# A decoder layer on eight cores: the second batch's keys are projected next to the first batch's, from the same landed chunk

## The chip, the cores and the metric

The kernel runs on one Trainium2 chip, on eight cores, with one program for all. Each core takes two of the sixteen batches and shares nothing with the others. A core has a matrix engine (PE, with its weight loads shown as PEld), a vector engine (DVE), an activation engine (ACT), a general engine (POOL) and a queue engine that issues transfers (SP). Each engine runs its own instruction list in order and waits on semaphores. The metric is the device time of one launch, in microseconds (us), which the slowest core sets.

## The reference

One decoder layer in fp32, for each batch of 128 tokens by 256 features:

```python
x = x + attn(layernorm(x), W_qkv, W_out, s)      # 32 query heads, 8 key/value heads of 64, rope, mask, sink
x = x + xattn(layernorm(x), ctx, Wq, w_kc_q, w_kc_kv, W_qr, W_kr, Wo)   # 16 heads over a latent context
x = x + ffn(layernorm(x), router_w, norm_w, gate_w, up_w, down_w)       # 8 experts, the best 2 weighed
# inside attn:
q, k, v = split(x @ W_qkv)                        # 2048, 512 and 512 columns
q, k = rope(q), rope(k)
w = softmax(concat(mask(q @ k.T / 8), s))[..., :-1]
return (w @ v) @ W_out
```

## The kernel before

Tokens lie on the 128 partitions. W_qkv is cut into six chunks of 512 columns, in the order k, q0, q1, q2, q3, v; each is 512 KB and lands in one of six `stage` buffers. A chunk holds two halves of 128 input features, so a projection is one multiplication by each half (a matmul of 128 rows into 512 columns), summed in a PSUM bank of `proj_ps`.

The two batches of a core are projected in different ways. The first batch's six projections read the chunk from `stage` as it landed, in plain fp32, as soon as it is there. The second batch's read a split copy: ACT rounds the chunk to a high half (`big_w_hi`, type fp32r), DVE subtracts and leaves the low half (`big_w_lo`; for two chunks POOL makes the high half), the tokens are split in the same way (`xn_t_hi`, `xn_t_lo`), and three fp32r products per half of the chunk (high by high, high by low, low by high) give the result: six matmuls. `split(k)` is that work on chunk k, `take_tokens(b)` that on the tokens of batch b, and `turn_norm(b)` is the transposition of the tokens on PE ahead of it.

After a projection come four steps, named for what they do: ACT copies the columns that rope leaves alone (`take_plain`), DVE multiplies the others by cosine and sine (`rotate`), DVE or POOL adds the two products (`add_rotated`, into a `roped` buffer), PE transposes the result (`turn_qk`), and ACT copies it to `k_t` or `q_t` (`take_qk`). Then follow the attention units 0 to 7, four of each batch: `scores(n)` on PE, `peaks(n)` on DVE (mask and row maximum), `exponentials(n)` on ACT, `inverse_sums(n)` on DVE, `normalise(n)` on POOL, `turn_weights(n)` and `weigh_values(n)` on PE, `project_out(n)` on PE. Units 8 to 11 are the cross attention. Work on the cross attention's folded weights (`fold_...`) is strewn in between.

The order of work is written out by hand: each engine has one list of calls, and what an engine does next is the next call of its list, even when it must wait. Two more lists by hand, `TURNS` and `BANKS`, say which of two PSUM banks each transposition and each projection takes, in turn; a new user waits for the one before the last in the list. Semaphores count: `projected` counts projections, `rot_done` and `roped_done` the rope steps, `qk_turned` the transpositions, so that their order is part of every wait.

## Time and profile before

| what | value |
|---|---|
| time, median of 3 runs | 141.97 us (141.45 to 142.67) |
| time of the profiled execution | 143.19 us |
| its span, from the first to the last instruction of the slowest core (core 5) | 141.5 us |
| spans of the eight cores | 138.2 to 141.5 us |
| busy: PE / DVE / ACT / POOL | 91% / 71% / 67% / 46% of the span |

The profile is of one execution, on its slowest core. The time of a launch is 1.69 us longer than the span of that core in this execution. Busy shares are means over a program with stages that have different limits: the share of a stage is read from the windows view, and what ends a wait from the timeline of one engine, where a bracket behind a row gives the idle time before it and its releaser.

### The profile page before, as it was taken

To read this page: it belongs to the slowest core of one execution; us is meant where nothing else is said; L and a number is where in the kernel's file an instruction comes from. 1 tells how busy PE (TensorE), PEld (TensorE's weight loads), DVE (VectorE), ACT (ScalarE), POOL (GpSimd) and SP (SyncE) were. 2 spreads that over 40 slices of the span, in tenths; PEclk is the share of its full clock that TensorE was granted. 3 is DMA by queue.
4 is the path that set the end of the run, shared out by engine and by line. 5 is a ranking of instruction groups with operands and counts; after the bars stand their busy time and mean duration, and the time that the engine had idled before them with its cause. 6 is when DMAs were issued, how large, how long until landed. Compare 5 with 4: busy or idle time off the path is not lost.

```text
span 141.5 us, 2997 instructions; the slowest of 8 cores (138.2 to 141.5 us)
## 1 busy us (share of the span) xinstructions
PE 128.6 (91%) x938; PEld 93.7 (66%) x938; DVE 100.6 (71%) x429; ACT 95.1 (67%) x298; POOL 65.6 (46%) x91
## 2 busy tenths in 40 slices
PE   0279989999999979999999999999999999999992
PEld 0123355487689667786968696774979756798782
DVE  0827489999697984646699260874984979799771
ACT  4115556999979488969969699689466577325330
POOL 4002240342999954995958699922305040600000
PEclk9999999999999999999999999999999999999999
DMA  4899999990099967999100000000000000000011
GB/s 113 141 274 306 289 245 268 285 330 35 0 250 310 385 248 229 237 272 392 65 0 5 0 0 5 0 2 0 5 2 0 0 0 0 5 2 0 0 37 37
DMA packets 6351, 16.89 MB, mean 119 GB/s; under 512 B 1472, under 2 KB 3136, under 8 KB 5952
## 3 DMA queue, kind: packets, MB, share of 16 engines
q1 hardware_dynamic: 6048, 16.54, 40.1%
q10 hardware_dynamic: 288, 0.16, 0.4%
q8 instruction: 7, 0.11, 0.3%
q14 instruction: 8, 0.07, 0.1%
HBM read 16.44 MB, written 0.26 MB: 118 GB/s over the span
## 4 chain that ended last, share of the span: by engine, by line
PE 53%; DVE 22%; POOL 6%; DMA 6%; ACT 5%; issue 5%; SPq 1%; DVEq 0%; ACTq 0%; POOLq 0%
PE turn_ps L422 9%; PE score_ps L506 6%; DMA stage<-in_wqkv 6%; PE pair_ps L550 6%; DVE probs L1002 5%; PE pair_ps L429 5%; PE proj_ps L471 4%; PE pair_ps L441 4%; PE pair_ps L431 4%; PE proj_ps L654 4%; PE proj_ps L639 3%; POOL wout_lo L1557 3%; DVE big_w_lo L948 2%; ACT probs L1331 2%; PE proj_ps L617 2%
## 5 line engine op out<-in xcount | busy, mean ns | idle before, releaser
L1331 ACT ACTIVATE probs<-probs,neg_peak 128x129 f32<-128x129 f32 (+1 forms) x96 | 37.3, 395 | 0.9 <-DVE neg_peak L1002 0.9
L1536 POOL TENSOR_TENSOR probs<-probs,inv_sum 128x1024 f32<-128x1024 f32 (+2 forms) x16 | 23.0, 1445 | 25.6 <-DVE inv_sum L1020 25.6
L1331 ACT ACTIVATION_READ_ACCUMULATOR probs<-probs,neg_peak 128x1 f32 x96 | 18.5, 193 | 0.0
L1002 DVE CUSTOM_DVE_ANT_0 probs<-score_ps,mask_sb,probs 128x128 f32<-128x128 f32 x64 | 18.2, 346 | 0.0
L1557 POOL TENSOR_TENSOR big_w_lo<-stage,big_w_hi 128x256 fp32r<-128x256 f32 x24 | 16.7, 737 | 2.9 <-ACT big_w_hi L1266 2.9
L422 PE MATMUL turn_ps<-ident_sb,probs 128*128 128x128 f32 x112 | 16.6, 278 | 1.5 <-ACT q_t L1303 0.7
L471 PE MATMUL proj_ps<-stage,xn_whole 128*128 128x512 f32 x24 | 15.2, 759 | 2.5 <-DMA stage<-in_wqkv 2.5
L422 PEld LDWEIGHTS turn_ps<-ident_sb,probs 128*128 128x128 f32 x112 | 12.5, 141 | 7.1 <-issue 3.1
L506 PEld LDWEIGHTS score_ps<-k_t,q_t 64*128 64x128 f32 x192 | 11.6, 187 | 3.6 <-issue 2.0
L506 PE MATMUL score_ps<-k_t,q_t 64*128 64x128 f32 x192 | 13.9, 285 | 0.0
L1266 ACT ACTIVATE big_w_hi<-stage 128x1024 fp32r<-128x1024 f32 x10 | 10.3, 1052 | 4.1 <-DMA stage<-in_wqkv 4.1
L1557 POOL TENSOR_TENSOR wout_lo<-stage,wout_hi 128x256 fp32r<-128x256 f32 x16 | 12.2, 796 | 1.7 <-ACT wout_hi L1266 1.7
L948 DVE TENSOR_TENSOR head_out_lo<-pair_ps,head_out_hi 128x512 fp32r<-128x512 f32 x12 | 8.2, 685 | 6.5 <-ACT head_out_hi L1356 6.5
L948 DVE TENSOR_TENSOR big_w_lo<-stage,big_w_hi 128x1024 fp32r<-128x1024 f32 x6 | 8.3, 1389 | 3.2 <-ACT big_w_hi L1266 3.2
L1356 ACT ACTIVATE head_out_hi<-pair_ps 128x512 fp32r<-128x512 f32 x12 | 7.1, 594 | 5.0 <-PE pair_ps L550 5.0
L471 PEld LDWEIGHTS proj_ps<-stage,xn_whole 128*128 128x128 f32 x24 | 4.9, 233 | 8.1 <-issue 3.5
L971 DVE SCALAR_TENSOR_TENSOR rot<-proj_ps,ln_also,rope_sb 128x256 f32<-128x256 f32 x16 | 7.0, 477 | 4.0 <-ACT roped L1292 4.0
L1350 ACT ACTIVATE probs_t<-turn_ps 128x512 f32<-128x512 f32 x11 | 6.6, 596 | 3.7 <-PE turn_ps L422 3.7
L429 PE MATMUL pair_ps<-wout_hi,head_out_hi 128*128 128x256 f32 x32 | 8.6, 302 | 0.0
L550 PE MATMUL pair_ps<-probs_t,v_n 128*64 128x512 f32 x32 | 8.6, 614 | 0.0
L1546 POOL TENSOR_TENSOR roped<-rot 128x128 f32<-128x128 f32 x12 | 5.3, 458 | 6.6 <-DVE rot L971 6.6
L422 PEld LDWEIGHTS turn_ps<-ident_sb,roped 128*128 128x128 f32 x40 | 4.5, 143 | 5.4 <-DVE roped L982 2.6
(154 smaller groups left out, 300.7 us busy)
## 6 DMA issues: line engine op xcount, KB each, us to landing
stage<-in_experts SPq DMA_DIRECT2D x6, 512.0 KB, 12.6
stage<-in_wqkv SPq DMA_DIRECT2D x5, 512.0 KB, 11.6
stage<-in_wout SPq DMA_DIRECT2D x4, 512.0 KB, 10.2
wq_sb<-in_wq SPq DMA_DIRECT2D x2, 1024.0 KB, 7.7
wo_sb<-in_wo_t SPq DMA_DIRECT2D x1, 2048.0 KB, 13.6
wkcq_sb<-in_wkcq_t SPq DMA_DIRECT2D x2, 384.0 KB, 10.9
wkcq_sb<-in_wkcq_t SPq DMA_DIRECT2D x6, 128.0 KB, 11.0
stage<-in_wqkv SPq DMA_DIRECT2D x2, 256.0 KB, 7.0
```

The source lines that it names most:

```text
L422: return nc.tensor.transpose(dst, src, ident_sb[:])
L429: nc.tensor.matmul(ps, left[0], right[0], start=start and i == 0, stop=False)
L471: last = nc.tensor.matmul(proj_bank("proj", b, seq)[:], xn_whole[:, c, :], chunk[:, c, :], start=c == 0, stop=c == DC - 1)
L506: last = nc.tensor.matmul(score_ps[j][:, m * P:(m + 1) * P], queries_of(n)[rows_j, m, :], k_t[b][rows_j, u, :], start=True, stop=True)
L550: last = nc.tensor.matmul(pv_ps[j * HD:(j + 1) * HD, :], values, probs_t[j][:], start=True, stop=True)
L948: return nc.vector.tensor_tensor(dst, whole, hi.bitcast(F32), ALU.subtract)
L1002: last = nc.vector.tensor_tensor_reduce(out=rows[buf][:, h, 1:P + 1], in0=score_ps[half][:, i * P:(i + 1) * P], in1=(mask_sb if masked els ...
L1266: nc.scalar.activation(split_place(k)[0], place, ACT.Copy).then_inc(w_hi, 1)
L1331: last = nc.scalar.activation(rows[buf][:, h, 0:count], rows[buf][:, h, 1:1 + count], ACT.Exp, bias=neg_peak[:, buf, h:h + 1], scale=-1.0, ...
L1356: nc.scalar.activation(flat(head_out[n % 2][0]), pv_ps, ACT.Copy).then_inc(o_hi, 1)
L1536: last = nc.gpsimd.tensor_tensor(probs[n % 4][:, part, :], probs[n % 4][:, part, :], inv_sum[:, n % 4, part][:, :, None].to_broadcast([P, ...
L1557: last = nc.gpsimd.tensor_tensor(lo[:, cols], landing(k)[0][:, cols], hi[:, cols].bitcast(F32), ALU.subtract)
```

## The change

`turn_norm(1)`, the transposition of the second batch's tokens, moves to the front of PE's list, between the two matmuls of the first batch's key projection. ACT then writes a plain copy of these tokens (`xn_second`, in the place of the unused high half of chunk 0) and at once their high half; DVE makes their low half. The second batch's key projection follows the first batch's, from the same chunk in `stage`, as two plain fp32 matmuls. Its rope steps follow on ACT and DVE (the sum, which was POOL's, is DVE's now), its transposition on PE comes behind that of q0, and ACT's copy to `k_t` behind that of q0. Chunk 0 is not split any more. The lists `TURNS` and `BANKS`, the choice of `roped` buffers and the counts in the waits follow the new order. Core of the diff:

```diff
-ROPE_BUF = {"k": 0, "q0": 1, "q1": 2, "q2": 0, "q3": 2}
+PROJ_ORDER = [(0, "k"), (1, "k")] + [(b, what) for b in range(2) for what in PROJ if what != "k"]
+ROPE_ORDER = [item for item in PROJ_ORDER if item[1] != "v"]
+QK_ORDER = [(0, "k"), (0, "q0"), (1, "k")] + [item for item in ROPE_ORDER[3:]]
+ROPE_BUF = dict(zip(ROPE_ORDER, [0, 1, 2, 0, 1, 2, 0, 2, 0, 2]))
...
-TURNS = [("ln", 0), ("k", 0), ("q0", 0), ("q1", 0), ("ln", 1), ("q2", 0), ("q3", 0), ("p0", 0), ("p1", 0),
+TURNS = [("ln", 0), ("ln", 1), ("k", 0), ("q0", 0), ("k", 1), ("q1", 0), ("q2", 0), ("q3", 0), ("p0", 0), ("p1", 0),
...
 # SP: the reload of stage 0 waits for the second batch's keys, no more for a split
-                    sp.wait_ge(*split_lo(k - NSTAGE))
+                    if k > NSTAGE:
+                        sp.wait_ge(*split_lo(k - NSTAGE))
                     if k - NSTAGE < NPROJ:
-                        sp.wait_ge(projected, k - NSTAGE + 1)
+                        sp.wait_ge(projected, projected_at(0 if k > NSTAGE else 1, PROJ[k - NSTAGE]))
...
 # PE: in project(b, what)
-                if b == 0:
+                if b == 0 or seq == 0:
                     pe.wait_ge(xn_t_ready, 1)
+                    if b:
+                        pe.wait_ge(whole_ready, 1)
...
-            project(0, "k")
+            project(0, "k", lambda: turn_norm(1))
+            project(1, "k")
             project(0, "q0")
             turn_qk(0, "k")
             project(0, "q1")
             turn_qk(0, "q0")
+            turn_qk(1, "k")
             project(0, "q2", lambda: scores(0))
             turn_qk(0, "q1")
             project(0, "q3")
             scores(1)
-            turn_norm(1)
             turn_qk(0, "q2")
             project(0, "v")
             fold_queries(0)
             scores(2)
             turn_qk(0, "q3")
-            project(1, "k")
             turn_weights(0)
...
             turn_weights(1, [("b", 0)])
-            turn_qk(1, "k")
             turn_qk(1, "q0")
...
 # DVE
-            split(0)
+            take_tokens(1)
             rotate(0, "k")
             add_rotated(0, "k")
+            rotate(1, "k")
+            add_rotated(1, "k")
             rotate(0, "q0")
...
             peaks(1, middle=[lambda: inverse_sums(0)])
-            take_tokens(1)
             split(3)
             split(4)
             peaks(2)
             inverse_sums(1)
-            rotate(1, "k")
             take_weights(0, both=True)
...
 # ACT
+                    if k == 1:
+                        nc.scalar.activation(flat(xn_whole[1]), norm_bank(k), ACT.Copy).then_inc(whole_ready, 1)
...
             take_tokens(0)
-            split(0)
+            take_tokens(1)
             take_plain(0, "k")
+            take_plain(1, "k")
             split(1)
             take_plain(0, "q0")
             take_qk(0, "k")
             split(2)
             take_plain(0, "q1")
             take_qk(0, "q0")
+            take_qk(1, "k")
             split(3)
...
-            take_tokens(1)
             take_qk(0, "q2")
...
-            exponentials(2, nothing, lambda: take_plain(1, "k"))
+            exponentials(2, nothing)
...
             def third_unit():
-                take_qk(1, "k")
                 take_qk(1, "q0")
...
 # POOL
             normalise(1)
-            add_rotated(1, "k")
             split(SPLIT_OUT)
```

Where the instructions stand now, first on PE, at the program's start. `stage0` is the key chunk, `stage1` that of q0, `xn_whole` and `xn_second` are the tokens of the first and of the second batch. Before, from the first matmul on:

```order
L471 MATMUL proj_ps0<-stage0,xn_whole 128x512 [waits ld_first_half,xn_t_ready]
L471 MATMUL proj_ps0<-stage0,xn_whole 128x512 [waits ld_stage0]
L471 MATMUL proj_ps1<-stage1,xn_whole 128x512 [waits ld_stage1,xn_t_ready]
L471 MATMUL proj_ps1<-stage1,xn_whole 128x512
L422 MATMUL turn_ps1<-ident_sb,roped0 128x128 [waits roped_done]
L422 MATMUL turn_ps1<-ident_sb,roped0 128x128 x3
L471 MATMUL proj_ps0<-stage2,xn_whole 128x512 [waits ld_stage2,xn_t_ready,rot_done]
L471 MATMUL proj_ps0<-stage2,xn_whole 128x512
L422 MATMUL turn_ps0<-ident_sb,roped1 128x128 [waits xn_t_ready,roped_done]
L422 MATMUL turn_ps0<-ident_sb,roped1 128x128 x3
L471 MATMUL proj_ps1<-stage3,xn_whole 128x512 [waits ld_stage3,xn_t_ready,rot_done]
L506 MATMUL score_ps0<-k_t0,q_t0 128x128 [waits k_ready,q_ready]
```

The same place in the changed kernel, up to the projection of q0 (`stage1`), and then from the transposition of q0 (`roped2`) to the scores:

```order
L495 MATMUL proj_ps0<-stage0,xn_whole 128x512 [waits ld_first_half,xn_t_ready]
L444 MATMUL turn_ps1<-ident_sb,xn 128x128 [waits xn_ready,ld_stage0]
L495 MATMUL proj_ps0<-stage0,xn_whole 128x512
L495 MATMUL proj_ps1<-stage0,xn_second_57 128x512 [waits ld_first_half,whole_ready,xn_t_ready]
L495 MATMUL proj_ps1<-stage0,xn_second_57 128x512 [waits ld_stage0]
L495 MATMUL proj_ps0<-stage1,xn_whole 128x512 [waits ld_stage1,xn_t_ready,rot_done]
...
L444 MATMUL turn_ps1<-ident_sb,roped2 128x128 [waits xn_t_ready,roped_done]
L444 MATMUL turn_ps1<-ident_sb,roped2 128x128 x3
L444 MATMUL turn_ps0<-ident_sb,roped1 128x128 [waits k_ready,roped_done]
L444 MATMUL turn_ps0<-ident_sb,roped1 128x128 x3
L495 MATMUL proj_ps0<-stage3,xn_whole 128x512 [waits ld_stage3,xn_t_ready,rot_done]
L530 MATMUL score_ps0<-k_t0,q_t0 128x128 [waits k_ready,q_ready]
```

Two transpositions of tokens and two matmuls of the second batch's keys now stand between the landing of chunk 0 and the projection of q0, and the transposition of these keys (four instructions on `roped1`) ahead of the first scores.

On DVE, the same stretch. `rot` holds the two products of rope, `roped` their sum. Before:

```order
L948 TENSOR_TENSOR big_w_lo<-stage0,big_w_hi 128x1024 [waits w_hi]
L971 SCALAR_TENSOR_TENSOR rot0<-proj_ps0,ln_rs0,rope_sb 128x256 [waits plain_out,ld_rope]
...
L982 TENSOR_TENSOR roped0<-rot0 128x8x16 [waits rot_done]
...
L971 SCALAR_TENSOR_TENSOR rot1<-proj_ps1,ln_also0,rope_sb 128x256 [waits plain_out]
...
L982 TENSOR_TENSOR roped1<-rot1 128x8x16 [waits rot_done]
...
L948 TENSOR_TENSOR big_w_lo<-stage1,big_w_hi 128x1024 [waits w_hi]
```

In the changed kernel:

```order
L971 TENSOR_TENSOR xn_t1_lo<-turn_ps1,xn_t1_hi 128x256 [waits xn_t_hi]
L994 SCALAR_TENSOR_TENSOR rot0<-proj_ps0,ln_rs0,rope_sb 128x256 [waits plain_out,ld_rope]
...
L1005 TENSOR_TENSOR roped0<-rot0 128x8x16 [waits rot_done]
...
L994 SCALAR_TENSOR_TENSOR rot1<-proj_ps1,ln_rs0,rope_sb 128x256 [waits plain_out]
...
L1005 TENSOR_TENSOR roped1<-rot1 128x8x16 [waits rot_done]
...
L994 SCALAR_TENSOR_TENSOR rot0<-proj_ps0,ln_also0,rope_sb 128x256 [waits roped_done,plain_out]
...
L1005 TENSOR_TENSOR roped2<-rot0 128x8x16 [waits rot_done]
...
L971 TENSOR_TENSOR big_w_lo<-stage1,big_w_hi 128x1024 [waits w_hi]
```

The split of chunk 0 is gone from there, and the rope steps of the second batch's keys stand ahead of those of q0.

On ACT, from the high half of the first chunk of W_out to unit 3 (`probs3`). Before:

```order
L1331 ACTIVATE probs2,row_sum<-probs2,neg_peak 128x129
L1292 ACTIVATE roped0<-proj_ps0,ln_rs0 128x16x16 [waits qk_turned,scale_ready,projected]
L1331 ACTIVATE probs2,row_sum<-probs2,neg_peak 128x129 x2
...
L1360 ACTIVATE fold_g1<-pair_ps 128x512 [waits fold_g_done]
L1292 ACTIVATE roped1<-proj_ps1,ln_also0 128x16x16 [waits qk_turned,scale_ready,projected]
...
L1331 ACTIVATE probs3,row_sum<-probs3,neg_peak 128x129 x3
L1298 ACTIVATE k_t1<-turn_ps1 128x512 [waits qk_turned]
L1303 ACTIVATE q_t0<-turn_ps0 128x512 [waits scored,qk_turned]
L1292 ACTIVATE roped2<-proj_ps1,ln_also0 128x16x16 [waits qk_turned,scale_ready,projected]
```

In the changed kernel:

```order
L1354 ACTIVATE probs2,row_sum<-probs2,neg_peak 128x129 x3
L1383 ACTIVATE fold_g1<-pair_ps 128x512 [waits fold_g_done]
L1315 ACTIVATE roped0<-proj_ps1,ln_also0 128x16x16 [waits qk_turned,scale_ready,projected]
...
L1354 ACTIVATE probs3,row_sum<-probs3,neg_peak 128x129 x3
L1326 ACTIVATE q_t0<-turn_ps0 128x512 [waits scored,qk_turned]
L1315 ACTIVATE roped2<-proj_ps1,ln_also0 128x16x16 [waits qk_turned,scale_ready,projected]
```

The second batch's keys are gone from there with two instructions: the copy of their plain columns, inside unit 2's exponentials, and the copy to `k_t1`, inside unit 3's.

## Rows read from the trace of the kernel before

**Rows 1.** Windows, core 5: length, busy (count) of PE, PEld, DVE, ACT, POOL, clock, DMA, GB/s:

```profile
21.00:34.30 13.30, 12.99 (x112) 8.68 (x113) 13.22 (x66) 11.75 (x46) 2.77 (x3) 1.00 0.84 247
34.30:52.20 17.90, 16.88 (x144) 12.67 (x140) 15.37 (x56) 14.67 (x51) 16.31 (x21) 1.00 0.70 235
52.20:108.60 56.40, 56.36 (x460) 43.56 (x461) 36.48 (x174) 45.60 (x149) 36.91 (x49) 1.00 0.25 76
```

**Rows 2.** Timeline of PE, core 5 (start, length, line, tiles, count, [idle before <- releaser]):

```profile
52.24 0.66 PE L422 MATMUL turn_ps<-ident_sb,probs 128*128 128x128 f32 x4 [0.72 <-ACT q_t L1303]
```

**Rows 3.** Spans of two cores:

```profile
core 1: 139.5 us, clock 1.000
...
core 5: 141.5 us, clock 1.000
```

**Rows 4.** Timeline of PE, core 1, two places:

```profile
9.83 4.96 PE L471 MATMUL proj_ps<-stage,xn_whole 128*128 128x512 f32 x6 [0.59 <-DMA stage<-in_wqkv]
...
18.24 1.16 PE L506 MATMUL score_ps<-k_t,q_t 64*128 64x128 f32 x16
```

**Rows 5.** Timeline of PE, core 5, from the first projection on:

```profile
6.97 2.04 PE L471 MATMUL proj_ps<-stage,xn_whole 128*128 128x512 f32 x2 [1.44 <-DMA stage<-in_wqkv]
10.06 5.33 PE L471 MATMUL proj_ps<-stage,xn_whole 128*128 128x512 f32 x6 [1.04 <-DMA stage<-in_wqkv]
15.23 0.60 PE L422 MATMUL turn_ps<-ident_sb,roped 128*128 128x128 f32 x4
15.67 1.88 PE L471 MATMUL proj_ps<-stage,xn_whole 128*128 128x512 f32 x4
18.24 0.66 PE L422 MATMUL turn_ps<-ident_sb,roped 128*128 128x128 f32 x4 [0.69 <-DVE roped L982]
...
19.69 1.16 PE L506 MATMUL score_ps<-k_t,q_t 64*128 64x128 f32 x16
...
31.26 0.72 PE L429 MATMUL proj_ps<-big_w_hi,xn_t_hi 128*128 128x512 f32 x2
31.82 0.63 PE L437 MATMUL proj_ps<-big_w_lo,xn_t_hi 128*128 128x512 f32 x2
32.29 0.62 PE L441 MATMUL proj_ps<-big_w_hi,xn_t_lo 128*128 128x512 f32 x2
```

**Rows 6.** Timeline of DVE, core 5:

```profile
13.66 0.53 DVE L982 TENSOR_TENSOR roped<-rot 128x128 f32<-128x128 f32 x2
...
16.85 1.33 DVE L982 TENSOR_TENSOR roped<-rot 128x128 f32<-128x128 f32 x2
...
21.01 0.06 DVE L999 MEMSET gate_keeper<- 128x1 f32 x1 [0.38 <-PE score_ps L506]
...
23.24 1.22 DVE L948 TENSOR_TENSOR big_w_lo<-stage,big_w_hi 128x1024 fp32r<-128x1024 f32 x1
...
28.78 0.42 DVE L948 TENSOR_TENSOR xn_t_lo<-turn_ps,xn_t_hi 128x256 fp32r<-128x256 f32 x1
...
29.12 1.71 DVE L948 TENSOR_TENSOR big_w_lo<-stage,big_w_hi 128x1024 fp32r<-128x1024 f32 x1
...
38.49 1.76 DVE L948 TENSOR_TENSOR big_w_lo<-stage,big_w_hi 128x1024 fp32r<-128x1024 f32 x1
```

**Rows 7.** Timeline of POOL, core 5:

```profile
16.93 1.10 POOL L1564 CAST big_w_hi<-stage 128x1024 fp32r<-128x1024 f32 x1 [2.85 <-DMA stage<-in_wqkv]
18.93 1.29 POOL L1564 CAST big_w_hi<-stage 128x1024 fp32r<-128x1024 f32 x1 [0.89 <-DMA stage<-in_wqkv]
...
27.85 1.90 POOL L1536 TENSOR_TENSOR probs<-probs,inv_sum 128x1024 f32<-128x1024 f32 x1 [0.33 <-DVE inv_sum L1020]
```

**Rows 8.** Timeline of ACT, core 5:

```profile
34.04 0.47 ACT L1292 ACTIVATE roped<-proj_ps,ln_rs 128x256 f32<-128x256 f32 x1
...
43.10 0.57 ACT L1298 ACTIVATE k_t<-turn_ps 128x512 f32<-128x512 f32 x1
```

**Rows 9.** Timeline of SP, core 5, one transfer's issue:

```profile
17.44 0.51 SPq L365 DMA_DIRECT2D stage<-in_wout  x1
```

More of the change, by code:

```diff
@@ L50, with projected_at, rope_at, turned_at @@
 NPROJ, NROPE = len(PROJ), len(ROPED)
-ROPE_BUF = {"k": 0, "q0": 1, "q1": 2, "q2": 0, "q3": 2}
-ROPE_BEFORE = {"k": 3 - NROPE, "q0": 1 - NROPE, "q1": 4 - NROPE, "q2": 0, "q3": 2}
+PROJ_ORDER = [(0, "k"), (1, "k")] + [(b, what) for b in range(2) for what in PROJ if what != "k"]
+ROPE_ORDER = [item for item in PROJ_ORDER if item[1] != "v"]
+QK_ORDER = [(0, "k"), (0, "q0"), (1, "k")] + [item for item in ROPE_ORDER[3:]]
+ROPE_BUF = dict(zip(ROPE_ORDER, [0, 1, 2, 0, 1, 2, 0, 2, 0, 2]))
+def projected_at(b, what):
+    return PROJ_ORDER.index((b, what)) + 1
+def rope_at(b, what):
+    return ROPE_ORDER.index((b, what))
+def turned_at(b, what):
+    return QK_ORDER.index((b, what)) + 1
+def turned_before(b, what):
+    earlier = [item for item in ROPE_ORDER[:rope_at(b, what)] if ROPE_BUF[item] == ROPE_BUF[b, what]]
+    return turned_at(*earlier[-1]) if earlier else 0
 SPLIT_OUT, SPLIT_FFN, NSPLIT = 6, 10, 16
@@ L70 @@
          ("p0", 11), ("p1", 11), ("h", 0), ("h", 1), ("h", 2), ("h", 3)]
-BANKS = [("proj", 0, s) for s in range(6)] + [
-    ("proj", 1, 0), ("proj", 1, 1), ("b", 0), ("proj", 1, 2), ("b", 1),
+BANKS = [("proj", 0, 0), ("proj", 1, 0)] + [("proj", 0, s) for s in range(1, 6)] + [
[1 row of a table added]
     ("at", 0), ("proj", 1, 3), ("at", 1), ("proj", 1, 4), ("a", 0), ("proj", 1, 5), ("at", 2), ("a", 1), ("at", 3),
@@ L250, in split_hi @@
                 return w_hi_pool, POOL_HI.index(k) + 1
-            return w_hi, k + 1 - sum(p < k for p in POOL_HI)
+            return w_hi, k - sum(p < k for p in POOL_HI)
         def split_lo(k):
             if k < SPLIT_OUT:
-                return qkv_lo, k + 1
+                return qkv_lo, k
             return (wout_lo, k - SPLIT_OUT + 1) if k < SPLIT_FFN else (expert_lo, k - SPLIT_FFN + 1)
@@ L294, in wait_proj_bank @@
             elif kind == "proj":
-                pe.wait_ge(rot_done, NROPE * BANKS[i][1] + which + 1)
+                pe.wait_ge(rot_done, rope_at(BANKS[i][1], PROJ[which]) + 1)
             else:
@@ L399, in _ @@
                 load_chunk(SPLIT_OUT + k, wout[:, k])
-            sp.wait_ge(projected, NPROJ + PROJ.index("q0") + 1)
+            sp.wait_ge(projected, projected_at(1, "q0"))
             sp.dma_start(wq_sb[:, 0:8], wq[:, 0:8]).then_inc(ld_wq[0], 16)
@@ L405, in _ @@
             load_expert(0)
-            sp.wait_ge(projected, NPROJ + PROJ.index("q2") + 1)
+            sp.wait_ge(projected, projected_at(1, "q2"))
             sp.dma_start(wq_sb[:, 8:16], wq[:, 8:16]).then_inc(ld_wq[1], 16)
@@ L470, in project @@
                             between()
-                        last = nc.tensor.matmul(proj_bank("proj", b, seq)[:], xn_whole[:, c, :], chunk[:, c, :],
+                        last = nc.tensor.matmul(proj_bank("proj", b, seq)[:], xn_whole[b][:, c, :], chunk[:, c, :],
                                                 start=c == 0, stop=c == DC - 1)
@@ L963, in rotate @@
             def rotate(b, what):
-                r, seq = ROPED.index(what), PROJ.index(what)
-                i = b * NROPE + r
+                seq = PROJ.index(what)
+                i = rope_at(b, what)
                 src = proj_bank("proj", b, seq)[:].rearrange("p (h t a d) -> p h t a d", t=2, a=2, d=16)[:, :, :, 0, :]
@@ L976, in add_rotated @@
             def add_rotated(b, what):
-                i = b * NROPE + ROPED.index(what)
+                i = rope_at(b, what)
                 dve.wait_ge(rot_done, i + 1)
-                dst = roped[ROPE_BUF[what]][:].rearrange("p h (t a) d -> p h t a d", a=2)[:, :, :, 0, :]
+                dst = roped[ROPE_BUF[b, what]][:].rearrange("p h (t a) d -> p h t a d", a=2)[:, :, :, 0, :]
                 for t in range(2):
@@ L1279, in take_plain @@
                 seq = PROJ.index(what)
-                act.wait_ge(projected, b * NPROJ + seq + 1)
+                act.wait_ge(projected, projected_at(b, what))
                 act.wait_ge(scale_ready, 1)
@@ L1294, in take_qk @@
             def take_qk(b, what):
-                act.wait_ge(qk_turned, b * NROPE + ROPED.index(what) + 1)
+                act.wait_ge(qk_turned, turned_at(b, what))
                 ps = turn_bank(what, b)
```

25 lines of the change are left out of this document (12 added, 13 removed), and 3 rows, old and new, of tables (BANKS, TURNS).

## The prediction

> **What bounds the kernel now.** I read the windows view first [rows 1]. In its third row, 52.2 to 108.6 us, PE is busy 56.36 of 56.40 us: nothing but PE counts there, and the end follows from the instant at which PE enters that stretch. In its first row, 21.0 to 34.3 us, DVE is busy 13.22 of 13.30 us (PE 12.99): DVE has no room there either. Between the two no engine is full. PE then enters the third stretch after a wait of 0.72 us for ACT's copy of unit 5's queries [rows 2]: a chain through ACT and DVE, not PE, sets the entry. Last, the cores: from the first scores to the end core 5 takes 141.5 - 19.69 = 121.8 us, core 1 139.5 - 18.24 = 121.3 us [rows 3 to 5]. The cores differ in when they come to their first scores, and behind these they are alike. So two questions make the sum: how much later do the first scores come, and how much of that is given back before 52.24 us?
>
> **Ahead of the first scores: PE.** A plain fp32 matmul of half a chunk stands as two records in the trace. On core 5 six of them run from 10.06 until the transposition at 15.23, 0.86 us apiece; the four from 15.67 on take 1.88 us, about 0.43 apiece [rows 5]. The granted clock prints 1.00 everywhere, but half the pace means the lower of the clock's two levels, 1.2 instead of 2.4 GHz; it rose at about 15.2 us, after PE had worked since 10.06 without a gap. PE starts there at the same landing in the changed kernel and has no gap either, so I leave the rise where it is. Until 15.2 us then fit the two token transpositions (0.43 us, twice the 0.11 apiece of the four at 15.23) and 5.5 of ten records (two of k, four of the new keys, four of q0); 4.5 records at 0.43 remain: q0 is done at 17.1 instead of 15.2 us, +1.9. From there k transposed (0.44), q1 (1.75), q0 transposed (0.44), the new keys transposed (0.44) and half of q2 (0.95) lead to scores at 21.1 instead of 19.69 us. That is +1.45 and not more, since core 5 loses a wait of 0.69 us for q0's rope [rows 5]. Core 1 had no such wait between its places [rows 4]: there the new work costs its price at the higher level, 0.43 + 4 x 0.43 + 0.44 = about 2.5 us.
>
> **Ahead of the first scores: DVE against POOL.** That wait of 0.69 us came from q0's rope sum on DVE: 1.33 us instead of 0.53, under POOL's cast of chunk 4 from 16.93 on [rows 6, 7]. In the changed kernel core 5 has the new keys projected at 15.4; ACT's copy (0.47) and the rotation (0.88) bring their sum to 17.0 us, under the same cast, so it ends at about 18.4; q0's rotation follows, its sum starts at 19.25, under the cast of chunk 5 from 18.93 on [rows 7], and ends at 20.3. PE wants it at 19.3. That is 1.0 us, and core 5 too is at +2.5. Bounds: +1.45 without such meetings, +2.5 with them or on a core like core 1. I take **+2.3**, near the upper end, since what core 1 shows has no luck in it.
>
> **Given back: DVE, nothing.** DVE's full stretch begins at 21.01 us with the peaks of unit 0, behind a wait for the scores [rows 6], so it passes the delay on. It loses the low half of the second batch's tokens, 0.34 us from 28.78 to 29.12. But the split behind it takes 1.71 instead of the 1.22 us of the one at 23.24 [rows 6], while POOL's normalisation runs until 29.75 us [rows 7]; begun 0.34 earlier it would wait 0.34 longer. So I count zero, and -0.34 as the other bound. The Trainium skill ("SBUF — State Buffer", "Who interferes with whom") has a rule on this: a DVE instruction with both inputs in SBUF and a GpSimd instruction that reads SBUF exclude each other, and the second waits for the whole of the first. By that rule the gain is zero and the sum below stays; by busy time alone it would be 0.34 lower. The split's two lengths agree with the rule.
>
> Chunk 0's own split (about 1.2 us on DVE, 1.05 on ACT) lay in idle time at the start, ahead of any wait that ends last: zero. The rope steps moved to DVE are in the sum above, by the instants.
>
> **Given back: ACT, 0.84 us.** In unit 2's exponentials the copy of the keys' plain columns (34.04, 0.36 us of ACT's time) and in unit 3's the copy to `k_t` (43.10, 0.48) disappear [rows 8]. Both lie on the chain to 52.24: exponentials of unit 2, plain columns of q0, rotation, split of chunk 5, peaks of unit 3, its exponentials, plain columns of q1, rotation, peaks of unit 4, its exponentials, copy of the queries. One more link may give: the split of chunk 5 takes 1.76 instead of 1.22 us [rows 6], under POOL's split of W_out, which now starts 0.87 us sooner after the normalisation, its rope sum of the keys being gone. Between 0 and -0.54; I take -0.3. ACT, DVE: **-1.15** together.
>
> **PE and the queues.** PE loses six fp32r matmuls (31.26 to 32.75 [rows 5], 1.49 us) and two transpositions of 0.44 us behind the first scores. That is worth nothing as long as the DVE stretch and the chain end last, since PE has 1.0 us of idle time between 34.3 and 52.2 us already [rows 1]. SP reloads `stage0` once the new keys are projected, about 15.5 us; it comes to that issue at 17.44 [rows 9], behind earlier transfers: zero, and 1 us late on a transfer that is read 15 us later if that cover were gone. The later loads wait for projections that move by less than the rest.
>
> **Sum.** +2.3 - 1.15 = +1.15 us on the profiled execution: 143.19 to 144.3. The three runs' median lies 1.22 us under that execution, so I forecast 141.97 + 1.15 = **143.1 us**. With the bounds above the change is 1.45 - 0.34 - 0.84 - 0.54 = -0.3 to 2.5 - 0.84 = +1.7 us; with the spread of the runs I put the forecast's own range at 142.5 to 143.9.
>
> **Rivals.** *PE is the bound all along.* In the stretch from 21.0 PE is busy 12.99 of 13.30 us; if the DVE stretch bends and the chain does not decide, only PE's own work counts: four records more (1.71) and 1.49 less, +0.2 us, and on core 5 0.69 us of waiting less. That gives 141.5 to 142.3, say 142.0. For it stands PE's share in that row, against it DVE's, which is higher, and the wait at 52.24 that PE has today. *The clock rises sooner.* PE's front has more work in one piece. Each us by which the level rises sooner gives back half a us; 3 us sooner, together with the first rival, would give 142.0 - 1.5 = 140.5. Against it: the work before 15.2 is without a gap today already, and core 1, whose six records from 9.83 took 4.96 us, rose little sooner [rows 4]. *Slower: q0's rope sum under POOL's cast of chunk 5, on any core.* Where nothing of the kind happened before, a cast of about 1.1 us [rows 7] can hold that sum back, and PE stands in order behind it with the transposition, the keys and the scores. It decides once the cast begins ahead of the sum and ends later than q1's projection, that is when chunk 5 lands between about 18 and 19 us. The price is up to 1.05 us on top of 2.5: 2.5 + 1.05 - 1.15 = +2.4, 144.4; less where the meeting is partial. For it stands core 5's row, against it that chunk 5's landing varies from core to core and the slowest core alone counts.
>
> **How the numbers follow.** The forecast has 0.60, PE as the bound 0.18, the sooner clock 0.05, the held sum 0.17. The range leaves out the sooner clock and the outer parts of the rest: 141.9 to 144.4 us. About 1% (1.4 us) is what a measurement of this kernel can tell from no change: the limits are 140.55 and 143.39. Some 0.22 of the forecast's 0.60 lies above the upper one, and the held sum with it: slower 0.39, faster 0.05, within 1% 0.56.
>
> **What would show it.** In the changed kernel's profile: 11 to 12.2 us from the landing of chunk 0's second half to the first scores, instead of 9.6; matmul records of 0.86 us apiece through most of the new keys; rope sums of the keys or of q0 above 1 us where a cast runs; DVE without a gap from the peaks of unit 0 to the reciprocal of unit 1, with a split behind the peaks of unit 1 that has grown to about 2 us; PE still waiting for ACT's copy of queries where it enters its full stretch, about 1.1 us later. The prediction is wrong if the first scores come less than 1.4 us later, or if DVE shows gaps in that stretch, so that PE leads.

## The result and the profile after

The changed kernel takes 143.78 us (median of 4 runs, 143.49 to 144.27) against 142.18 us of the kernel before beside it: ratio 1.0121, 95% interval 1.0065 to 1.0176. Timed again in the last experiment it gave 1.0141 (1.0088 to 1.0194). The forecast was 143.1 us, range 141.9 to 144.4. Comparisons leave out runs in which cores were held at a lower granted clock or which lay over 1.5% above the fastest of their kernel; all runs with all edits together were such runs, and the profiled executions of the late turn and of the kernel before with filler and early router too.

Two places show the loss. The first is the spread of the cores. Two lines of the list of cores in the changed kernel's profiled execution (143.62 us), answering to [rows 3]:

```profile
core 2: 141.9 us, clock 0.998
...
core 7: 137.8 us, clock 1.000
```

Core 2 decides. The second place is the way to the first scores. Timeline of PE on core 2 (start, length, line, tiles, count, [idle before <- releaser]), answering to [rows 5]; L495 is the plain projection, `xn_second` the second batch's tokens, L530 the scores:

```profile
6.05 2.07 PE L495 MATMUL proj_ps<-stage,xn_whole 128*128 128x512 f32 x2 [0.47 <-ACT xn_whole L1292]
9.73 0.69 PE L444 MATMUL turn_ps<-ident_sb,xn 128*128 128x128 f32 x2 [1.60 <-DMA stage<-in_wqkv]
10.21 1.91 PE L495 MATMUL proj_ps<-stage,xn_whole 128*128 128x512 f32 x2
11.91 3.49 PE L495 MATMUL proj_ps<-stage,xn_second 128*128 128x512 f32 x4
15.24 1.88 PE L495 MATMUL proj_ps<-stage,xn_whole 128*128 128x512 f32 x4
...
21.00 1.16 PE L530 MATMUL score_ps<-k_t,q_t 64*128 64x128 f32 x16
```

The same stretch on core 7, the quickest:

```profile
7.80 0.63 PE L444 MATMUL turn_ps<-ident_sb,xn 128*128 128x128 f32 x2
8.22 1.20 PE L495 MATMUL proj_ps<-stage,xn_whole 128*128 128x512 f32 x2
9.26 1.88 PE L495 MATMUL proj_ps<-stage,xn_second 128*128 128x512 f32 x4
10.97 1.98 PE L495 MATMUL proj_ps<-stage,xn_whole 128*128 128x512 f32 x4
...
16.84 1.16 PE L530 MATMUL score_ps<-k_t,q_t 64*128 64x128 f32 x16
```

On core 2 the four records of the new keys take 3.49 us, 0.86 apiece, the lower clock level; on core 7 they take 1.88, 0.43 apiece. By this pace the rise came at about 15 us on core 2 and at 8.6 on core 7 (an estimate: so many records at 0.86 us, and the rest at 0.43, as fill the row). The same reckoning on all eight cores gives 8.6 to 15.1 us, 11.2 on the mean; for the kernel before it gives 11.4 to 15.2 us, 13.9 on the mean. What PE did before differs: core 7 goes from the first half of the chunk to the transpositions without a gap, core 2 waits 1.60 us for the second half. The other cores don't keep this order: core 4 has no gap there and rises at 11.3 us, core 5 waits 0.43 us and rises at 10.4. From the start of the transpositions to the first scores core 2 needs 11.27 us, core 7 9.04; the mean of the eight cores is 10.0. The kernel before needed 8.7 from its first matmul by the second half.

Behind the first scores the cores are alike again, 120.8 to 121.0 us to the end (before 121.2 to 121.8). Windows of core 2, answering to [rows 1] (length, busy of PE, PEld, DVE, ACT, POOL, clock, DMA share, GB/s), and PE's entry into its full stretch, answering to [rows 2]:

```profile
23.00:36.50 13.50, 12.29 (x127) 8.31 (x126) 13.47 (x63) 12.37 (x50) 3.61 (x4) 1.00 0.78 213
36.50:54.00 17.50, 16.22 (x124) 12.36 (x124) 14.29 (x55) 13.88 (x47) 15.74 (x19) 1.00 0.79 245
54.00:110.00 56.00, 55.99 (x457) 42.97 (x457) 35.47 (x171) 45.62 (x150) 36.67 (x48) 1.00 0.23 75
```

```profile
52.71 0.66 PE L444 MATMUL turn_ps<-ident_sb,probs 128*128 128x128 f32 x4 [0.78 <-ACT q_t L1326]
```

DVE is full in the first window (13.47 of 13.50 us), PE in the third (55.99 of 56.00), and PE still enters it behind ACT's copy of the queries. It does so on all eight cores now (0.77 to 0.80 us); in the kernel before it did on cores 3, 4, 5 and 7 only (0.72 to 0.74 us), and on the other four PE came there without a wait. Timeline of DVE on core 2, first its full stretch, answering to [rows 6], then the router's weights (first and last, L1091 and L971) and the copy behind them (L1074):

```profile
22.33 0.06 DVE L1022 MEMSET gate_keeper<- 128x1 f32 x1 [0.81 <-PE score_ps L530]
...
30.10 3.18 DVE L971 TENSOR_TENSOR big_w_lo<-stage,big_w_hi 128x1024 fp32r<-128x1024 f32 x2
...
35.39 0.19 DVE L1043 RECIPROCAL inv_sum<-row_sum 128x8 f32<-128x8 f32 x1
...
45.58 1.63 DVE L1091 TENSOR_SCALAR router_f<-router_sb,norm_sb 128x8 f32<-128x8 f32 x2
...
47.66 0.66 DVE L971 TENSOR_TENSOR router_both<-router_f,router_both 128x16 fp32r<-128x16 f32 x1
48.24 0.68 DVE L1074 COPY fold_b<-proj_ps 128x512 f32<-128x512 f32 x1
```

From the first scores (21.00) to the reciprocal at 35.39 it is 14.39 us, and the pair of splits at 30.10 takes 3.18 us. In the kernel before, core 5 (first scores at 19.69):

```profile
29.12 2.85 DVE L948 TENSOR_TENSOR big_w_lo<-stage,big_w_hi 128x1024 fp32r<-128x1024 f32 x2
...
34.08 0.19 DVE L1020 RECIPROCAL inv_sum<-row_sum 128x8 f32<-128x8 f32 x1
```

It was 14.39 us there too (within 0.01 us on all cores of both kernels), and the pair took 0.33 us less. The router's weights begin 24.58 us behind the first scores and hold DVE for 2.66 us. In the kernel before, core 1 (first scores at 18.24):

```profile
44.21 1.07 DVE L1068 TENSOR_SCALAR router_f<-router_sb,norm_sb 128x8 f32<-128x8 f32 x2
...
45.83 0.68 DVE L1051 COPY fold_b<-proj_ps 128x512 f32<-128x512 f32 x1
```

They began 25.97 us behind its first scores and took 1.62 us. So 1.39 us given back between these two cores had shrunk to 0.35 when the copy began. That is the wide end: in the kernel before the router's weights took 1.4 to 1.6 us on four cores and 2.4 on the four that wait for ACT's copy. On the mean of the eight cores they began 25.90 us behind the first scores before and 24.58 now, the copy 27.88 and 27.24: 1.32 us had shrunk to 0.64. On POOL, core 2 of the changed kernel, this stood beside them:

```profile
44.87 1.89 POOL L1559 TENSOR_TENSOR probs<-probs,inv_sum 128x1024 f32<-128x1024 f32 x1
46.73 0.86 POOL L1569 TENSOR_TENSOR roped<-rot 128x128 f32<-128x128 f32 x2
```

### The profile page after: what moved, and what is told of

It is laid out like the page before. It is cut to its first block, busy times and chain, and to the rows that moved or that the text cites. A ratio compares the mean times of both kernels' runs of the same rounds, so it can differ in the third digit from the quotient of the medians.

```text
span 141.9 us, 2991 instructions; the slowest of 8 cores (137.8 to 141.9 us)
## 1 busy us (share of the span) xinstructions
PE 129.0 (91%) x936; PEld 93.6 (66%) x936; DVE 99.1 (70%) x430; ACT 94.6 (67%) x298; POOL 65.5 (46%) x89
## 4 chain that ended last, share of the span: by engine, by line
PE 58%; DVE 19%; ACT 10%; DMA 6%; issue 4%; POOL 1%; SPq 1%; DVEq 0%; ACTq 0%; POOLq 0%
PE turn_ps L444 10%; PE proj_ps L495 7%; PE pair_ps L574 6%; PE score_ps L530 6%; DMA stage<-in_wqkv 6%; ACT probs L1354 5%; PE pair_ps L451 4%; PE proj_ps L678 4%; PE pair_ps L463 4%; PE pair_ps L453 4%; DVE probs L1025 4%; PE proj_ps L663 3%; PE proj_ps L641 2%; DVE rot L994 2%; ACT stage L1417 2%
## 5 line engine op out<-in xcount | busy, mean ns | idle before, releaser
L495 PE MATMUL proj_ps<-stage,xn_whole 128*128 128x512 f32 x24 | 13.7, 682 | 0.5 <-ACT xn_whole L1292 0.5
L530 PEld LDWEIGHTS score_ps<-k_t,q_t 64*128 64x128 f32 x192 | 11.6, 187 | 3.6 <-issue 2.0
L530 PE MATMUL score_ps<-k_t,q_t 64*128 64x128 f32 x192 | 13.9, 285 | 0.0
L971 DVE TENSOR_TENSOR head_out_lo<-pair_ps,head_out_hi 128x512 fp32r<-128x512 f32 x12 | 8.2, 685 | 6.5 <-ACT head_out_hi L1379 6.5
L1287 ACT ACTIVATE big_w_hi<-stage 128x1024 fp32r<-128x1024 f32 x9 | 9.3, 1052 | 0.0
L444 PE MATMUL turn_ps<-ident_sb,xn 128*128 128x128 f32 x8 | 2.2, 367 | 6.5 <-DVE xn L909 4.9
L453 PE MATMUL pair_ps<-wout_lo,head_out_hi 128*128 128x256 f32 x32 | 7.9, 279 | 0.0
L1025 DVE DVE_READ_ACCUMULATOR2_ANT neg_peak<- 128x1 f32 x96 | 7.8, 81 | 0.0
## 6 DMA issues: line engine op xcount, KB each, us to landing
wo_sb<-in_wo_t SPq DMA_DIRECT2D x1, 2048.0 KB, 15.1
```

What stands on the lines that cost most here:

```text
L444: return nc.tensor.transpose(dst, src, ident_sb[:])
L453: nc.tensor.matmul(ps, left[0], right[1], start=False, stop=False)
L495: last = nc.tensor.matmul(proj_bank("proj", b, seq)[:], xn_whole[b][:, c, :], chunk[:, c, :], start=c == 0, stop=c == DC - 1)
L530: last = nc.tensor.matmul(score_ps[j][:, m * P:(m + 1) * P], queries_of(n)[rows_j, m, :], k_t[b][rows_j, u, :], start=True, stop=True)
L1025: last = nc.vector.tensor_tensor_reduce(out=rows[buf][:, h, 1:P + 1], in0=score_ps[half][:, i * P:(i + 1) * P], in1=(mask_sb if masked els ...
L1287: nc.scalar.activation(split_place(k)[0], place, ACT.Copy).then_inc(w_hi, 1)
```

## The experiments

My theory at the start: the work that the change puts on PE ahead of the first scores is paid in full at the clock of its place, as DVE leaves no gap behind it, and what ACT gives back is mostly lost again at the router's weights. The rivals: PE's slack absorbs the work, or the clock's rise is the whole price.

Each kernel is compared with runs of the one before on the same chip. "Mean core" and "slowest" are spans, averaged over the runs compared (for the kernel before, over those beside the experiments); the last two columns are means over the eight cores of the profiled execution.

| kernel | ratio (95%) | mean core | slowest | first scores at | from there to the end |
|---|---|---|---|---|---|
| before | | 138.97 | 140.42 | 17.83 | 121.57 |
| changed | 1.0121 (1.0065 to 1.0176) | 139.90 | 142.05 | 18.65 | 120.91 |
| changed, timed again | 1.0141 (1.0088 to 1.0194) | 140.26 | 142.40 | 19.63 | 120.94 |
| before, spare work | 1.0121 (1.0062 to 1.0179) | 140.76 | 142.75 | 18.77 | 121.75 |
| changed, earlier keys | 1.0029 (0.9993 to 1.0064) | 139.77 | 140.86 | 18.28 | 121.08 |
| changed, router early | 1.0048 (0.9997 to 1.0099) | 139.67 | 141.51 | 18.88 | 120.61 |
| before, router early | 0.9956 (0.9924 to 0.9989) | 139.06 | 140.22 | 17.32 | 121.42 |
| changed, filler | 0.9935 (0.9896 to 0.9973) | 138.50 | 139.73 | 17.54 | 121.03 |
| before, filler | 0.9918 (0.9882 to 0.9953) | 138.44 | 139.71 | 15.99 | 122.08 |
| changed, late turn | 1.0094 (1.0059 to 1.0130) | 140.09 | 141.88 | 18.63 | 121.16 |
| changed, keys, bank, router | 0.9979 (0.9944 to 1.0013) | 138.48 | 139.89 | 17.02 | 120.81 |
| before, spare work and filler | 0.9938 (0.9903 to 0.9972) | 138.81 | 139.75 | 16.86 | 122.05 |
| before, filler, router early | 1.0010 (0.9975 to 1.0046) | 138.96 | 140.74 | 16.21 | 122.88 |

**The added work alone, in the kernel before.**

```diff
 ...
-            project(0, "k")
+            project(0, "k", spare_turns)   # 2 transpositions of xn into q0's bank
+            spare_keys()                   # 2 plain fp32 products of stage0 into it
             project(0, "q0")
```

> The kernel before, with nothing moved: TensorE alone gets the work that the change puts ahead of the first scores, two transpositions between the two products of the first keys and two plain fp32 products of 512 columns behind them, into a bank that is still free and is overwritten afterwards (they add nothing to the output). Theory 1 (work ahead of the first scores is paid in full, at the clock of that place, because VectorE leaves no gap behind them): first scores some 1.3 us later on the mean of the eight cores, up to 2.5 on a core that is still at half clock, and the time 1.3 to 2.3 us longer, 143.5 to 144.5, at or a little above the changed kernel, since nothing is given back. Rival (TensorE waits for VectorE at 21 to 36 us anyway, so its extra work is absorbed there): within 0.3 us of the kernel before.

(The spare products read `stage0` longer, so SP's reload of it waits for one more projection.) Measured: 1.0121, as much as the whole change, with the first scores 0.94 us later on the mean. PE on core 7 (L745 is the spare work):

```profile
8.69 0.69 PE L422 MATMUL proj_ps<-ident_sb,xn 128*128 128x128 f32 x2 [0.76 <-DMA stage<-in_wqkv]
9.17 1.91 PE L471 MATMUL proj_ps<-stage,xn_whole 128*128 128x512 f32 x2
10.87 3.58 PE L745 MATMUL proj_ps<-stage,xn_whole 128*128 128x512 f32 x4
14.29 1.88 PE L471 MATMUL proj_ps<-stage,xn_whole 128*128 128x512 f32 x4
...
19.62 1.16 PE L506 MATMUL score_ps<-k_t,q_t 64*128 64x128 f32 x16
```

Down to q0's product at 14.29 all of it ran at half clock, as on core 2 of the changed kernel; on cores 0, 4 and 5 the four spare records took 1.88 us, the full pace. The work was not absorbed, so the rival falls: this work in this place is enough for the loss. What the change gives back shows only in the stretch behind the first scores (121.75 here, 120.91 there); the ratios' intervals are too wide for it.

**The new work in PE's wait for the landing.**

```diff
 ...
-            project(0, "k", lambda: turn_norm(1))
-            project(1, "k")
+            turn_norm(1)
+            project_keys()   # k, new keys on half 1; wait; k, new keys on half 2
```

> The changed kernel with the second batch's tokens transposed right behind the first batch's and the first of the new keys' two products placed ahead of the wait for the chunk's second half, so that both run while TensorE waits for that half. Theory 1 (the cost is what stands between the landing of the second half and the first scores): that stretch gets shorter by 0.69 of transpositions and one product of 0.43 to 0.86, so 1.1 to 1.5 us less to the first scores and in the time, 142.2 to 142.7. Rival A (only the order of the landings and the clock decide; TensorE would be at half clock that much longer): within 0.4 us of the changed kernel. Rival B (an earlier busy TensorE gets its full clock earlier as well): 2 us or more off, 141.8 or less.

Measured: 1.0029, about 1.3 us below the changed kernel, the number of theory 1 but not its way: a shorter stretch on every core would have moved the mean core too, and that hardly moved (139.77 against 139.90 and 140.26). The slowest did, by 1.2 to 1.5 us. PE on core 0 shows why (L519 is the interleaved projection):

```profile
5.46 0.69 PE L444 MATMUL turn_ps<-ident_sb,xn 128*128 128x128 f32 x2 [0.36 <-DVE xn L927]
5.94 1.91 PE L519 MATMUL proj_ps<-stage,xn_whole 128*128 128x512 f32 x2
7.65 1.92 PE L519 MATMUL proj_ps<-stage,xn_second 128*128 128x512 f32 x2
9.37 1.21 PE L519 MATMUL proj_ps<-stage,xn_whole 128*128 128x512 f32 x2
10.41 1.02 PE L519 MATMUL proj_ps<-stage,xn_second 128*128 128x512 f32 x2
12.12 1.98 PE L495 MATMUL proj_ps<-stage,xn_whole 128*128 128x512 f32 x4 [0.69 <-DVE rot L1012]
```

PE has no gap from 5.46 us on and reaches 0.43 us a record within the product at 9.37; on all eight cores it did so between about 9 and 11 us. So the gain is the late cores', by a sooner rise as rival B had it. A new wait of 0.69 us on every core takes part of it back: q0's projection waits until the rotation of the first keys has freed its bank.

**The router's weights earlier,** in the changed kernel and in the one before.

```diff
             take_weights(0, both=True)
+            router_weights()
             rotate(1, "q0")
 ...
             rotate(1, "q1")
-            router_weights()
             fold_b_out(1)
```

> The changed kernel with the router's weights (four short VectorE instructions) made earlier in VectorE's list, between the copies of the first unit's turned weights and the rotation of the second batch's first queries, where VectorE waits 1.9 us for ScalarE's plain half. Theory 1 (ScalarE did give 1.1 to 1.4 us back by the third unit, and 1.05 of it is lost where these four instructions meet GpSimd's work on the shared SBUF access and take 2.67 us in place of 1.62): 0.5 to 1.0 us less than the changed kernel, 142.8 to 143.3. Rival (fold_b and the fourth unit wait for something else, TensorE's order or ScalarE): within 0.3 us of the changed kernel.

> The kernel before with the same move of the router's weights. Theory 1: VectorE's gap there is only 1.1 us, so the move saves less than in the changed kernel, 0 to 0.6 us, 141.5 to 142.2. Rival (the move is worth the same in both, so it tells nothing of the change): as much as in the changed kernel.

Measured: from the first scores to the end 120.61 instead of 120.91 in the changed kernel, 121.42 instead of 121.57 in the other. The ratios (1.0048, 0.9956) look better than that, but the changed kernel's interval overlaps the one without the move, and the mean core of the other did not get shorter; I count 0.30 and 0.15 us. DVE on core 6 of the first (first scores at 20.98):

```profile
43.80 0.64 DVE L1074 COPY fold_b<-proj_ps 128x512 f32<-128x512 f32 x1
...
46.03 0.68 DVE L1074 COPY fold_b<-proj_ps 128x512 f32<-128x512 f32 x1
```

The second copy now comes 25.05 us behind the first scores instead of 27.24. Only 0.4 us of these 2.2 reach the scores of unit 5, since PE's own work leads from there. So the loss at the router's weights is real, but it hid little: theory 1 had 0.5 to 1.0.

**Filler for PE at the start,** in both kernels.

```diff
-WARM = (0, 0)
+WARM = (10, 6)   # products of 128 columns ahead of and behind turn_norm(0)
```

> The changed kernel with filler for TensorE: ten products of 128 columns ahead of the first transpositions and six behind them, on zeros, into a bank that is free there; nothing else changes. Theory 1 with the clock's part (most of the price of the added work is that it stands at half clock: the changed kernel's core 2 ran ten records at 0.86 us behind the landing where the quick cores ran two or three): with a busy TensorE ahead of the landing the clock rises sooner on every core, the late cores lose 1 to 3 us, and the time falls to 140.5 to 142.5. Rival (the rise follows the steady work behind the landing alone, and the filler is idle time in another form): within 0.4 us of the changed kernel.

> The kernel before with the same filler. Theory 1 with the clock's part: gains as well, 1 to 2.5 us, 139.5 to 141, and what is left between it and the changed kernel with filler is the added work at full clock less what ScalarE gives back, 0.2 to 1.0 us. Rival (the clock's part is the whole price of the change): the two with filler take the same time. Rival (the filler does nothing): within 0.4 us of the kernel before.

(The "ten records" in the first of these was a miscount: on core 2 it was six behind the landing.) Measured: 0.9935 and 0.9918. Both beat both kernels, and the change no longer costs anything that can be told: 0.2% with intervals far wider (theory 1's 0.2 to 1.0 us is not excluded). PE on core 2 of the changed kernel with filler (L758):

```profile
1.04 4.29 PE L758 MATMUL pair_ps<-no_mask 128*128 128x128 f32 x20 [1.04 <-POOL no_mask L1636]
...
5.39 1.50 PE L758 MATMUL pair_ps<-no_mask 128*128 128x128 f32 x12
...
8.42 0.44 PE L444 MATMUL turn_ps<-ident_sb,xn 128*128 128x128 f32 x2 [0.67 <-DMA stage<-in_wqkv]
8.69 1.02 PE L495 MATMUL proj_ps<-stage,xn_whole 128*128 128x512 f32 x2
9.55 1.88 PE L495 MATMUL proj_ps<-stage,xn_second 128*128 128x512 f32 x4
11.27 1.98 PE L495 MATMUL proj_ps<-stage,xn_whole 128*128 128x512 f32 x4
...
17.13 1.16 PE L530 MATMUL score_ps<-k_t,q_t 64*128 64x128 f32 x16
```

All new work runs at 0.43 us a record, although PE waits 0.67 us for the second half. In the kernel before with filler PE has longer waits, core 1:

```profile
7.83 1.13 PE L471 MATMUL proj_ps<-stage,xn_whole 128*128 128x512 f32 x2 [0.33 <-DMA stage<-in_wqkv]
10.43 1.96 PE L471 MATMUL proj_ps<-stage,xn_whole 128*128 128x512 f32 x4 [1.48 <-DMA stage<-in_wqkv]
...
24.88 1.69 PE L585 MATMUL pair_ps<-wkcq_sb,wqr_sb 128*64 128x128 f32 x32 [0.37 <-DMA wkcq_sb<-in_wkcq_t]
```

It waits for the second chunk (on all eight cores, 0.17 to 1.51 us, 0.89 on the mean; in [rows 5] it did not) and for the latent keys' weights `wkcq_sb` (on six cores, up to 1.44 us; without filler on two, up to 0.24). So part of the new work fits into a wait. By these rows it takes 0.27 us (transpositions of tokens), 4 x 0.43 (new keys) and 0.44 (their transposition), 2.43 us; less the 0.89 us of wait 1.54 are left, and the first scores do come 1.55 us later than without the change (17.54 against 15.99). Behind them 1.05 us come back (121.03 against 122.08): 0.66 came back without filler too, and the kernel before with filler has lost 0.5 us there, where the waits for `wkcq_sb` stand.

**The new keys transposed behind the first scores.**

```diff
 ...
             turn_qk(0, "q0")
-            turn_qk(1, "k")
             project(0, "q2", lambda: scores(0))
             turn_qk(0, "q1")
+            turn_qk(1, "k")
 ...
```

> The changed kernel with the four transpositions of the new keys moved from ahead of the first scores to behind those of q1, and ScalarE's copy of them behind q1's. Theory 1 (whatever stands ahead of the first scores is paid): the first scores 0.43 to 0.45 us sooner, nothing lost behind them on TensorE; ScalarE's copy of 0.6 us now stands ahead of the first exponentials, which costs nothing as they wait for the peaks: 0.2 to 0.5 us less than the changed kernel. Rival (the scores wait for ScalarE's copy of q0 and not for TensorE): no change.

Measured: 1.0094, interval overlapping. The stretch behind the first scores grew by 0.25 us (121.16), so of the 0.44 saved ahead of them 0.2 at most remained. Inconclusive, too small for this measurement.

**Earlier keys, a bank of their own and the early router together.** To the two edits shown, this adds `pv_ps` for the new keys' projection:

```diff
 ...
         def proj_bank(*item):
+            if item == ("proj", 1, 0):
+                return pv_ps
 ...
```

> The changed kernel with three edits together: the second batch's tokens and the first of the new keys' products ahead of the wait for the chunk's second half (as run by itself before), the new keys projected into a bank that the kernel first uses much later, so that q0's projection need not wait for the first keys' rotation (0.69 us of wait in the run with the first edit), and the router's weights made early. Theory 1: first scores 0.69 us sooner than with the first edit alone (18.28 us on the mean of the cores, so 17.6), and from there to the end 120.6 in place of 121.08: 1.1 us less than the first edit alone, 141.5 to 142.0, which is also below the kernel before. Rival (a rotation or a copy of ScalarE's takes the place of the wait): 142.3 to 142.8, no better than the first edit with the router's move, and the first scores at 18.1 to 18.4.

Measured: 0.9979. The first scores came at 17.02 on the mean, sooner than the 17.6 expected, the rest took 120.81. The loss is gone, without filler; that it beats the kernel before is not shown, the interval holds 1.

**The added work at full clock.** The spare work of the first experiment and the filler, in the kernel before.

> The kernel before with the filler and with the two spare transpositions and two spare fp32 products ahead of the first scores (the first experiment's, overwritten and no part of the output). It tells why the change cost nothing with filler. Theory 1 (the added work still delays the first scores at full clock, by 1.1 us, and the changed kernel earns it back on ScalarE later): 0.7 to 1.3 us longer than the kernel before with filler, 142.1 to 142.8. Rival (at full clock the added work runs in TensorE's wait for the second chunk and costs nothing): within 0.3 us of the kernel before with filler, 141.1 to 141.7.

Measured: 0.9938 against 0.9918 without the spare work. The 0.3 us between them is what the rival allowed, not the 0.7 to 1.3 of theory 1; the intervals leave room for both, but not for the 1.7 us of the first experiment. In the profiled executions the first scores do come 0.87 us later (16.86 against 15.99), near theory 1's 1.1, and the mean core is 0.85 us longer; over all runs compared the mean cores lie 0.37 us apart and the slowest 0.04. So at full clock the work still delays the first scores, and how much of that reaches the time is not settled.

**All edits and ten fillers; the kernel before with filler and early router.**

> The changed kernel with the earlier tokens and new keys, their own bank, the router's weights made early, and the ten fillers ahead of the first transpositions (none behind them). Theory 1: the half-clock records ahead of the first scores (about 4 of 0.86 in the run without filler) go, the first scores come 0.8 to 1.7 us sooner, at 15.5 to 16.3, and the time is 140.2 to 141.2, below every kernel so far. Rival (TensorE then waits for the second chunk's landing at 10.1 to 10.4 and the first scores cannot come before 16.2; later chunks and splits then bind): no better than the changed kernel with filler alone, 141.2 to 141.8.

> The kernel before with the filler and the router's weights made early, as what the last version has to beat. Theory 1 (the two gains add up, 0.8 and 0.3 to 0.6): 140.6 to 141.2. Rival (with the filler VectorE has no gap left for the router's weights): as the kernel before with filler, 141.2 to 141.7.

The first took 153.59 us, but it has no run to compare. Its first scores came at 16.66 on the mean, later than hoped and close to the rival's 16.2. The cores that were not held back in its six runs span 137.7 us on the mean (136.6 to 140.4), less than the mean core of any kernel in the table; what the launch would take with all eight so is not shown. The second was no better than the kernel before (1.0010), so the gains do not add up. PE on its core 5, the slowest:

```profile
27.83 2.40 PE L585 MATMUL pair_ps<-wkcq_sb,wqr_sb 128*64 128x128 f32 x32 [2.85 <-DMA wkcq_sb<-in_wkcq_t]
```

PE waited 2.85 us for `wkcq_sb`, and behind the wait the 32 records took 2.40 us instead of 1.69 (core 1 above). In 10 of the 12 executions of this kernel some core shows a mean granted clock of 0.988 or a little less, as core 5 does here; in those of the kernel before beside the experiments it is 15 of 88, in those of the changed kernel none of 10. No trace shows whether a wait stands behind it there too.

**The changed kernel again.**

> The changed kernel itself, beside the others on the same chip. Theory 1 (its time is set by the core whose clock rises last, so its cores lie further apart than those of the kernels with filler): 143.3 to 144.1, 1.9 to 2.7 us above the changed kernel with filler, with 2 us or more between the slowest core and the mean. Rival (the first measurement was of one chip's cores): within 1 us of the kernel before.

Measured: 1.0141; the median of 144.3 us lies 0.2 above theory 1's range, and it is 2.9 us above the changed kernel with filler instead of 1.9 to 2.7. The slowest core is 2.1 us above the mean core, as theory 1 said, with filler 1.2. One thing differs from the first execution: on five cores PE waits 0.32 to 0.70 us for q0's rope sum ahead of the first scores. On core 1, the slowest, PE, DVE and POOL:

```profile
19.93 1.09 PE L444 MATMUL turn_ps<-ident_sb,roped 128*128 128x128 f32 x8 [0.44 <-DVE roped L1005]
18.78 1.09 DVE L1005 TENSOR_TENSOR roped<-rot 128x128 f32<-128x128 f32 x2
18.48 1.04 POOL L1587 CAST big_w_hi<-stage 128x1024 fp32r<-128x1024 f32 x1 [1.47 <-DMA stage<-in_wqkv]
```

## Why the prediction was right or wrong

The sign was right and the time lay in the range, 0.7 us above the forecast; the largest chance had gone to a change within 1%, and the measured 1.2% lies just above that. The steps were less right than the time. By its own sign (first scores less than 1.4 us later) the prediction fails in the first execution and holds in the repetition, and that errors of both signs cancel in the sum is luck. By its steps:

- **What bounds the kernel:** right for the changed kernel: PE full in the third window, DVE in the first, entry behind ACT's copy of the queries. For the kernel before it was read on core 5 alone, and it holds on four cores; on cores 0, 1, 2 and 6 PE entered without that wait.
- **PE ahead of the first scores:** the mechanism was right, as the spare work shows, but "I leave the rise where it is" failed. The rise spread from about 9 to 15 us over the cores and came 2.7 us sooner on the mean (1.5 in the repetition). At the prediction's own half us for each, that gives back about 1.3 and 0.8 us of the +2.3. In the profiled executions the first scores came 0.8 us later on the mean (1.8 in the repetition) and 1.3 us later on the slowest core (2.1), instead of 2.3. A slip, too: the price at the higher level takes 0.43 us for the token transpositions, which is that of the lower level; with filler they took 0.27.
- **DVE against POOL:** it happens, but not on every core that counts. In the first execution two cores had a rope sum under a cast (1.22 us on core 3, with 0.57 us of wait on PE; 1.33 on core 4, with none); core 2, which decided, had none. In the repetition PE waited on five cores, on the deciding one 0.44 us; the prediction took about 1.0.
- **Given back by DVE, nothing:** right, to 0.01 us, and by the way it said: the pair of splits grew by the 0.33 us by which it began sooner.
- **Given back by ACT, 1.15:** mis-sized. Up to the router's weights 1.1 to 1.9 us came back, 1.32 on the mean (the split of chunk 5 went from 1.76 us on core 5 to 1.28 on core 2, as the term had it), at the end 0.66 us (121.57 to 120.91). The sum had no term for these weights; and as moving them showed, PE's own work holds most of the rest. The cores that had waited for ACT's copy gained 0.9 us (121.8 to 120.9), the four others 0.4 (121.3 to 120.9).
- **The sum:** +1.15, measured +1.6 (+1.9 in the repetition). Two terms were too large, in opposite directions, and one was missing: the eight cores draw different instants of the rise, the slowest counts, and it lies 2.1 us above the mean core instead of 1.4 before. Over both series the mean core lost about 1.1 us, the spread adds 0.7.
- **Rivals:** PE as the bound all along does not fit: it gave 141.5 to 142.3 us, and PE lost six matmuls (1.49 us) and two transpositions behind the first scores while that stretch got only 0.66 us shorter. (The spare work does not speak against it: work added to a full PE would cost as well.) The sooner clock did occur, on half the cores and more, and made the mean core's loss smaller, but it hardly reached the time, since the late cores decide. The held rope sum was seen on core 3 in the first execution and did not decide; in the repetition it stood on the slowest core with 0.44 us of its 1.05.

What is shown: the added work ahead of the first scores costs as much as the change, and with filler neither that work nor the change costs anything beyond the intervals (0.2 to 0.3 us by the ratios, with some 0.7 us of room). What stays open: how much of that is the clock itself and how much the waits for landings that a quicker PE runs into; no run held one of them still.

## What to carry to other kernels

Price work that is moved to a program's start by the pace of the matmul records there, on every core, and ask whether a wait covers it; here the same work cost 1.2% behind a landing and nothing measurable where PE was at full clock or waiting, though it came later to the first scores there too. With eight cores, look at the spread as well as the mean: an edit can leave the mean core alone and still move the slowest by over 1 us. A term given back along a chain counts only up to the next engine that is full.

## What the runs showed of the hardware

In the kernels without filler the granted clock printed 1.00 in the windows of the first 15 us while plain records took 0.86 us, twice the later 0.43; the pace of equal matmuls tells the level there. Behind PE's wait of 2.85 us for a transfer, once PE had been at full pace, the column did show it. Windows of core 5, kernel before with filler and early router (the clock stands ahead of the DMA share):

```profile
24.00:27.80 3.80, 0.98 (x3) 0.16 (x2) 3.80 (x17) 3.63 (x17) 2.19 (x2) 1.00 1.06 220
...
29.00:30.00 1.00, 1.00 (x18) 0.73 (x16) 0.00 (x0) 0.00 (x0) 0.00 (x0) 0.50 1.11 299
...
31.00:32.00 1.00, 1.00 (x12) 0.94 (x10) 0.00 (x0) 0.00 (x0) 0.00 (x0) 0.53 1.01 371
32.00:33.00 1.00, 1.00 (x10) 0.87 (x7) 0.71 (x6) 0.22 (x1) 0.00 (x0) 1.00 0.86 325
```

PE was busy 0.98 of the 3.80 us ahead of 27.8; then it is full, at a granted clock of 0.50 until about 32 us. On core 4 of the same execution the column shows 0.50 from 11 to 13 us, behind a wait of 2.07 us for the first chunk's second half. So what filler at the start gains can be lost to a later wait for a transfer.
